# Running the mixture stage's ends inside the attentions on either side, and writing normalised rows straight into three routing records

### What does this kernel compute?

```python
x = _layernorm(x + _L0_attn_ref(x, ...))   # 16 heads of 8, rotary, causal
x = _layernorm(x + _L0_ffn_ref(x, ...))    # one expert of 8 per token
x = _layernorm(x + _L1_attn_ref(x, ...))   # window of 65 keys (0.7) and 25 global keys (0.3)
x = _layernorm(x + _L1_ffn_ref(x, ...))    # two experts of 8 per token, hidden 512

# _L0_ffn_ref
chosen = jnp.argmax(jnp.einsum('bsh,eh->bse', x, gate_w), axis=-1)
onehot = jax.nn.one_hot(chosen, gate_w.shape[0], dtype=x.dtype)
return x + jnp.einsum('bsef,bse->bsf', jnp.einsum('bsh,efh->bsef', x, expert_w), onehot)
```

### Which lines change?

- `F0`'s functions no longer run as a stage: they return single pieces (`prepare`, `step`, `back`, ...), and the attentions call a hook, `other(i, j, u)`, behind each unit of the unrolled iterations.
- In the last two iterations of the first attention (16 and 17) the hook runs the preparation of group 0 and its steps 0 to 3 (0 to 4 on DVE). Group 0's first transposes are released by the first four normalised tiles and stand in iteration 16.
- In iteration -1 of the second attention (its preparation of batch 0) the hook runs steps 1 to 7 of the last group; that group's transposes back, residual, statistics and normalisation stand in iterations 0 and 1.
- To have the banks for this, the mixture's tokens and gates move from banks 0 and 1 to 2 and 3, and its last transposes back go to bank 7. The last two weight stores move behind the start of the second attention on SyncE.
- ACT writes the normalised rows of the second attention for both choices into the record `xs`, in one instruction of twice the columns; the buffer `x_b` and the DMA copy from it fall away. There are three records, the third in the memory of `x_b`; `layernorm` waits until the record's rows of three pairs before are sent.

```diff
+
 def ring_of(i):
 
-    return i // 2 % 2
+    return (i // 2 - 2) % RINGS
 
 
 def sent_before(i):
 
-    return 128 * ((i // 2 - 2) // 2)
+    return 128 * ((i // 2 - 2) // RINGS)
 
...
@@ -326,7 +333,7 @@
 
         def round_rt():
             bank_read("rt", i, p, th)
-            pe.wait_ge(L.xs_in, 16 * (i - 2))
+            pe.wait_ge(L.x_out, 2 * (i - 2))
             for a in range(4):
                 m = turn(T.mi[1][:, a * P:(a + 1) * P], T.xs[ring_of(i)][:, 0, a, 0:D])
...
@@ -453,6 +460,8 @@
 
         if th.first:
             round_xt(0, 0)
+        if isinstance(i, int):
+            other(i, -1, 0)
         for j in range(4):
             for u in range(L.units):
                 if th.scores:
...
         def layernorm():
             act.wait_ge(L.rstd, L.deviation_steps * (fin + 1))
+            at = i + 2 - i % 2
+            if fin == 0:
+                for stored in T.parts_out:
+                    act.wait_ge(stored, 8 * GROUPS)
+            wait(act, L.sent[ring_of(at)], sent_before(at))
             for tau in range(2):
-                act.activation(W.x_next[:, 2 * fin + tau:2 * fin + tau + 1, :], T.r[:, tau:tau + 1, :], ACT.Identity,
+                act.activation(T.xs[ring_of(at)][:, :, 2 * (fin % 2) + tau, 0:D],
+                               T.r[:, tau:tau + 1, :].to_broadcast([P, 2, D]), ACT.Identity,
                                scale=T.rs2[:, tau:tau + 1], bias=T.shift[:, tau:tau + 1]).then_inc(L.x_out, 1)
 
         if th.first:
             keep_xt(0)
...
@@ -1048,17 +1075,6 @@
         elif th.turn_x:
             sp.wait_ge(L.xt_done, i + 1)
             load(i + 2, p)
-        def gather_pair():
-
-            sp.wait_ge(L.x_out, 2 * (i - 2))
-            if i == 4:
-                for stored in T.parts_out:
-                    sp.wait_ge(stored, 8 * GROUPS)
-            wait(sp, L.sent[ring_of(i)], sent_before(i))
-            for choice in range(2):
-                sp.dma_start(T.xs[ring_of(i)][:, choice, :, 0:D],
-                             W.x_next[:, 2 * (i - 4):2 * (i - 2), :]).then_inc(L.xs_in, 16)
-
         def spread_queries():
 
...
-                for h in range(2):
-                    load_weights(g + 1, 1 - p, h)
-
-    def epilogue():
+    def last_stored():
         for h in range(2):
             store_weights(GROUPS - 1, (GROUPS - 1) % 2, h)
 
-    groups(prologue, body, epilogue)
+    for g in range(2):
+        for h in range(2):
+            load_weights(g, g, h)
+    sp.dma_start(W.x_rows[E * REGION:XR_ROWS, :], W.pads[E * BLOCK:(E + SPARE) * BLOCK, :]).then_inc(M.spare_in, 16)
+    for g in range(1, GROUPS):
+        for h in range(2):
+            store_weights(g - 1, (g - 1) % 2, h)
+        if has_next(g):
+            for h in range(2):
+                load_weights(g + 1, (g + 1) % 2, h)
+    return last_stored
 
 
...
+def bank_back(T, g):
+
+    return T.gb[0] if g == GROUPS - 1 else T.fm[0]
 
...
-    def prologue():
-        for part in range(3):
-            prepare(0, 0, part)
-        for e in range(2):
-            spread_gates(pe, M, T, 0, 0, e)
...
+    def step(g, e):
+        p = g % 2
+        if e + 2 < E:
+            spread_gates(pe, M, T, g, p, e + 2)
+        elif has_next(g):
+            spread_gates(pe, M, T, g + 1, 1 - p, e + 2 - E)
+        if e == 0:
+            wait(pe, M.yt_kept, g - 1)
+        pe.wait_ge(M.xm_done, E * g + e + 1)
+        pe.matmul(T.yb[p][:, :], W.expert[:, e * D:(e + 1) * D], T.xm[e % 4], start=e == 0,
+                  stop=e == E - 1).then_inc(M.y_done, 1)
+        if e in (0, 1, 4) and has_next(g):
+            prepare(g + 1, 1 - p, (0, 1, 4).index(e))
+        if e == 2 and has_last(g):
+            back(g - 1)
+
+    work = Tensors()
...
-        T.yb, T.gb = bank[4:6], bank[6:8]
-        T.xs = [sb(f"xs{q}", [P, 2, 4, XW]) for q in range(2)]
+        T.fm, T.gb, T.yb = [bank[2], bank[3]], [bank[7], bank[6]], [bank[5], bank[4]]
+        xs = [sb(f"xs{q}", [P, 2, 4, XW]) for q in range(2)]
+        T.xs = [x.ap() for x in xs] + [x_b.ap().rearrange("p a d -> p (a d)")[:, 0:8 * XW].rearrange(
+            "p (c a w) -> p c a w", c=2, a=4)]
...
-            attention_pe(pe, L0, T, W0)
-            pe.wait_ge(L0.exp_done, 3 * 4 * B)
+            mixture = one_expert_pe(pe, F0, T, V0, x_b, L0.x_out)
+            last = GROUPS - 1
+
+            def beside_first(i, j, u):
+                if (i, j, u) == (B, 3, 0):
+                    pe.wait_ge(L0.red_done, 3 * 4 * B)
+                    pe.wait_ge(const_in, n_const)
+                    pe.wait_ge(once, 11)
+                    mixture.prepare(0, 0, 0)
+                if (i, j, u) == (B, 3, 2):
+                    mixture.prepare(0, 0, 1)
+                if (i, j, u) == (B + 1, 0, 1):
+                    mixture.prepare(0, 0, 2)
+                    pe.wait_ge(L0.exp_done, 3 * 4 * B)
+                    for e in range(2):
+                        spread_gates(pe, F0, T, 0, 0, e)
+                if (i, j, u) == (B + 1, 0, 2):
+                    mixture.step(0, 0)
+                if (i, j, u) == (B + 1, 1, 0):
+                    mixture.step(0, 1)
+                if (i, j, u) == (B + 1, 1, 1):
+                    mixture.step(0, 2)
+                if (i, j, u) == (B + 1, 2, 0):
+                    mixture.step(0, 3)
+
+            def beside_second(i, j, u):
+                if (i, j, u) == (-1, -1, 0):
+                    mixture.step(last, 1)
+                if (i, j, u) == (-1, 0, 0):
+                    mixture.step(last, 2)
+                if (i, j, u) == (-1, 1, 0):
+                    mixture.step(last, 3)
+                if (i, j, u) == (-1, 1, 1):
+                    mixture.step(last, 4)
+                if (i, j, u) == (-1, 1, 2):
+                    mixture.step(last, 5)
+                if (i, j, u) == (-1, 2, 0):
+                    mixture.step(last, 6)
+                if (i, j, u) == (-1, 2, 1):
+                    mixture.step(last, 7)
+                if (i, j, u) == (-1, 3, 2):
+                    pe.wait_ge(F0.r_done, last)
+                    pe.wait_ge(F0.gt_kept, GROUPS)
+                if (i, j, u) == (0, 0, 3):
+                    mixture.back(last)
+                if (i, j, u) == (1, -1, 0):
+                    pe.wait_ge(zeroed, 14)
+                    pe.wait_ge(F0.r_done, GROUPS)
+
+            attention_pe(pe, L0, T, W0, beside_first)
+            for e in range(4, E):
+                mixture.step(0, e)
+            for g in range(1, last):
+                for e in range(E):
+                    mixture.step(g, e)
             pe.wait_ge(L0.r_done, B)
-            pe.wait_ge(L0.red_done, 3 * 4 * B)
-            pe.wait_ge(const_in, n_const)
-            pe.wait_ge(once, 11)
-            one_expert_pe(pe, F0, T, V0, x_b, L0.x_out)
-            pe.wait_ge(zeroed, 14)
-            pe.wait_ge(F0.r_done, GROUPS)
-            pe.wait_ge(F0.gt_kept, GROUPS)
-            attention_pe(pe, L1, T, W1)
+            pe.wait_ge(L0.on_done, B)
+            mixture.step(last, 0)
+            attention_pe(pe, L1, T, W1, beside_second)
...
+            def beside_first(i, j, u):
+                if (i, j, u) == (B, 3, 2):
+                    mixture.keep_tokens(0, 0)
+                if (i, j, u) == (B + 1, 0, 1):
+                    act.wait_ge(zeroed, 11)
+                    mixture.keep_gates(0, 0)
+                if (i, j, u) == (B + 1, 0, 2):
+                    mixture.keep_tokens(1, 1)
+
+            def beside_second(i, j, u):
+                if (i, j, u) == (0, -1, 0):
+                    mixture.keep_outputs(last, 1)
+                    mixture.normalise(last - 1)
+                if (i, j, u) == (1, -1, 0):
+                    act.wait_ge(F0.back_done, GROUPS)
+                    act.wait_ge(F0.lo_done, 2 * GROUPS)
+                if (i, j, u) == (1, 0, 3):
+                    mixture.normalise(last)
+
+            attention_act(act, L0, T, W0, beside_first)
             act.wait_ge(L0.pv_done, 4 * B)
-            act.wait_ge(zeroed, 11)
-            one_expert_act(act, F0, T, V0, x_a)
-            act.wait_ge(F0.back_done, GROUPS)
-            attention_act(act, L1, T, W1)
+            for g in range(last):
+                p = g % 2
+                if g > 0:
+                    mixture.keep_tokens(g + 1, 1 - p)
+                for h in range(2):
+                    mixture.upper_weights(g, p, h)
+                mixture.keep_gates(g + 1, 1 - p)
+                if g > 0:
+                    mixture.normalise(g - 1)
+                mixture.keep_outputs(g, p)
+            for h in range(2):
+                mixture.upper_weights(last, 1, h)
+            attention_act(act, L1, T, W1, beside_second)
...
+            def beside_first(i, j, u):
+                if (i, j, u) == (B, 3, 2):
+                    dve.wait_ge(const_in, n_const)
+                    mixture.route(0)
+                if (i, j, u) == (B + 1, 0, 1):
+                    dve.wait_ge(L0.pv_done, 4 * B)
```

(123 more changed lines are left out.)

91 lines of the change are left out of this document (41 added, 50 removed).

### What did one profiled run look like?

The page is one execution under the profiler, slowest core; times in us unless marked ns, Lnnn a source line. Parts: engine busy times, 40 slices in busy tenths (PEclk is TensorE's granted clock), DMA queues, the critical chain, the costliest instruction groups (busy, mean ns, idle before and its releaser), DMA issues. The chain is left out here.

```text
span 1071.8 us, 26595 instructions
## 1 busy us (share of the span) xinstructions
PE 929.1 (87%) x7176; PEld 706.4 (66%) x7176; DVE 767.5 (72%) x3527; ACT 578.8 (54%) x1234; POOL 668.3 (62%) x1412
## 2 busy tenths in 40 slices
PE   2999999999988997799999999999988329999940
PEld 1777777777755553677787777777776318888830
DVE  3788888888855776467777877788783328888846
ACT  2466666666642342355555566555653117777724
POOL 4466666766651343166768888888886524666665
PEclk9899999999997998599999999999996559999975
DMA  6121112121104333021111121221211177777727
GB/s 187 29 48 34 46 31 51 26 51 26 43 12 168 118 128 128 22 48 26 48 27 54 41 75 39 59 56 38 60 39 34 50 229 236 242 233 250 234 65 210
DMA packets 69196, 94.88 MB, mean 89 GB/s; under 512 B 13560, under 2 KB 42360, under 8 KB 68928
## 3 DMA queue, kind: packets, MB, share of 16 engines
q1 hardware_dynamic: 58864, 79.90, 25.7%
q0 software_dynamic: 4992, 10.30, 2.8%
q10 hardware_dynamic: 5232, 3.42, 1.2%
HBM read 49.22 MB, written 24.77 MB: 69 GB/s over the span
## 5 line engine op out<-in xcount | busy, mean ns | idle before, releaser
L569 ACT ACTIVATE p<-bank 128x512 f32<-128x512 f32 (+2 forms) x384 | 215.5, 566 | 188.9 <-PE bank L409 98.3
L721 DVE CUSTOM_DVE_ANT_0 bank<-bank,causal 128x128 f32<-128x128 f32 (+1 forms) x512 | 169.8, 388 | 57.3 <-PE bank L381 40.3
L721 DVE CUSTOM_DVE_ANT_0 bank<-bank,band 128x160 f32<-128x160 f32 x512 | 156.4, 347 | 73.2 <-PE bank L377 72.0
L953 POOL TENSOR_SCALAR_AFFINE_SELECT p<-p 128x380 f32<-128x380 f32 (+1 forms) x256 | 146.9, 603 | 51.4 <-ACT p L569 50.3
L721 DVE DVE_READ_ACCUMULATOR2_ANT nm<- 128x1 f32 x1024 | 145.7, 142 | 0.0
L1734 POOL DMA_INDIRECT y_rows<-p,later x92 | 100.0, 1087 | 72.2 <-DVE p L1687 50.9
L934 POOL TENSOR_SCALAR_AFFINE_SELECT p<-p 128x256 f32<-128x256 f32 (+1 forms) x192 | 90.7, 484 | 69.6 <-ACT p L569 64.9
L377 PE MATMUL bank<-ks,qs 128*128 128x186 f32 x512 | 117.1, 313 | 4.4 <-DVE nm L729 4.3
L409 PE MATMUL bank<-qs,ks 128*128 128x160 f32 x512 | 101.5, 302 | 0.0
L377 PEld LDWEIGHTS bank<-ks,qs 128*128 128x128 f32 x512 | 80.6, 199 | 30.9 <-issue 18.8
L1627 ACT ACTIVATE p<-bank,wb 128x512 f32<-128x512 f32 x92 | 63.6, 691 | 38.7 <-PE bank L1558 36.8
(11 more groups left out here) (216 smaller groups left out, 2322.9 us busy)
## 6 DMA issues: line engine op xcount, KB each, us to landing
qs<-parts SPq DMA_DIRECT2D x46, 512.0 KB, 5.3
qs<-qf SPq DMA_DIRECT2D x88, 128.0 KB, 2.4
later<-xr SPq DMA_DIRECT2D x23, 260.0 KB, 3.7
qs<-later SPq DMA_DIRECT2D x40, 128.0 KB, 2.4
parts<-xs SPq DMA_DIRECT2D x8, 512.0 KB, 2.8
xs<-x_b SPq DMA_DIRECT2D x16, 256.0 KB, 2.9
p<-in_w SPq DMA_DIRECT2D x12, 256.0 KB, 3.4
xin<-in_x SPq DMA_DIRECT2D x16, 128.0 KB, 2.1
```

Source lines behind the costliest of these rows:

```text
L569: act.activation(pb[:, :, :].rearrange("p u c -> p (u c)")[:, lo:lo + cols], bank[:, 0:cols], ACT.Exp, scale=SCALE).then_inc(L.exp_done, 1)
L721: return dve.tensor_tensor_reduce(at, at, mask, -1.0, -BIG, ALU.add, ALU.min, nm[:, item:item + 1])
L953: pool.affine_select(out=at, in_=at, compare_op=ALU.is_ge, fill=0.0, base=base, pattern=[[0, 4], [sign, hi - lo]], channel_multiplier=-sig ...
```

### How long did it take before?

| | |
|---|---|
| median of 3 runs | 1070.99 us (1069.17 to 1071.86) |
| the profiled execution's own time | 1073.57 us |
| its span | 1071.8 us |
| mean granted TensorE clock | 0.918 |
| busy over the span: PE, DVE, POOL, ACT | 87%, 72%, 62%, 54% |

### What was expected?

TensorE sets the pace on both sides of each seam; at the seams, single chains across in-order engines do. Gains 11 + 16 + 2.5 = 29.5 us give 1041.5, taken as 1042 us, range 1032 to 1055.

### What happened to the run time?

Run time went down by 1.5%.

| | before | after |
|---|---|---|
| median | 1072.51 us (7 runs) | 1058.46 us (7 runs) |
| lowest and highest | 1069.17, 1086.89 | 1057.69, 1068.54 |
| the profiled execution's own time | 1073.57 us | 1068.54 us |
| mean granted TensorE clock, profiled execution | 0.918 | 0.915 |

The ratio of after to before is 0.9854, with a 95% interval of 0.9812 to 0.9895: the change makes the kernel faster by about 14 us, or 1.5%, half of the 29.5 us forecast. The ratios here are taken over the fast runs of each comparison, so they are not quite the quotients of the medians beside them.

A forecast was written before the change was run, and what follows sets the result against it.

The forecast's parts named there:

- the first seam: First attention into mixture: four expert steps in the attention's tail lengthen it 5 us; 11 of 16.3 us gained.
- the second seam: Last mixture group to second attention's first scores: preparation and way back overlap other work; 16 of 22 us gained.
- The end: Routing chain of the last pair: without the 2.9 us copy from x_b into the record, 2.5 us come back.
- The warning of the other side: Both seams: in-order mixture steps hold up attention, sent-row waits stall ScalarE 2 us every second iteration; 1075 us, slower 0.03.

### Why was the prediction wrong in size and right in direction?

It was forecast that overlapping the mixture stage with both attentions and writing the routed rows directly saves 11 us at the first seam, 16 us at the second and 2.5 us at the end, together 29.5 us and 1042 us in all (1032 to 1055). Measured were 1058.5 us against 1072.5 us, a ratio of 0.9854 (0.9812 to 0.9895). The direction held; the size was half, and outside the range. Added up from the stretches between landmarks of the traces, the gains are 0.8 us at the first seam, 11.3 us at the second and 3.5 us at the routing's end, and 1.0 us is lost behind it: 14.6 us, against 14.1 us between the medians.

**The main cause of the faster time** is the second seam. The last group's way back to normalised rows no longer stands ahead of the next attention, and seven expert steps run beside the preparation of its first batch. With that overlap alone undone the kernel took 1075.4 us and its ratio to before was 0.996 (0.9919 to 1.0002), 0.0106 or 11.4 us above that of the changed kernel; the stretch from the mixture's first transposes back to the first normalisation of the second attention was 154.9 us without the overlap (mean of four traces) and 143.6 us with it (mean of three). No run separates the two parts of the overlap, or the higher clock that comes with it (0.79 in place of 0.57 from 418 to 450 us). The mechanism was forecast right and mis-sized: 16 us against 11.3. The first scores start 13.1 us earlier across that seam (94.9 us, mean of the same four traces, against 81.8, of the three); the estimate of 16 let the work be stretched "a little". The wait behind the last expert step did shrink by more than 16 us, from 21.9 us (420.4 to 442.3) to 4.4 (420.3 to 424.7). But that step itself came 4.1 us later, counted from the first transposes back (73.2 us before, 77.3 after). In the trace ScalarE's copies of the last outputs and weights stand ahead of its copy of the first turned batch (TensorE idles 1.05 us there), and the queries' parts, ready at 413.2 and 415.4 us, are turned at 417.4 and 419.8, behind expert steps. With three of the steps moved behind those transposes the scores came another 2.3 us earlier. The first normalisation came hardly earlier for it (142.8 us, against 143.1 to 144.1).

**The step that failed** is the first seam's. The prediction let four expert steps fill the gaps of the attention's tail and lengthen it by only 5 us, what doesn't fit in the gaps, so that 11 of 16.3 us remain. That counts the work and leaves out its order. The tail is one chain: normalised values, their transposes, a copy, the output projection, the residual. Expert steps put in front of its links hold up the chain, and through it the steps that follow. The last values were ready at 316.4 us and turned at 321.7; the projection's end came 13.8 us after the last values' matmuls (312.5 to 326.3), where it had been 5.5 us (315.6 to 321.1). That is a lengthening of 8.3 us, not of 5. VectorE waited 6.2 us for the projection ahead of its next product, TensorE then 1.9 and 1.3 us for VectorE. After the first of these waits the granted clock averaged 0.66 from 330 to 340 us (0.50 is 1.2 GHz, 1.00 is 2.4 GHz), so that the steps that followed ran partly at the lower level. Between the projection and the end of expert step 3, where the forecast had nothing left of 16.3 us, 3.3 us remained; and from there to the mixture's first transposes back it took 13.5 us where it had been 9.8. Together: 8.3 us lost, 13.0 gained, 3.7 lost, 1.0 us gained in these two traces. The whole stretch, from the next to last residual of the attention to the mixture's first transposes back, was 34.4 us in the mean of three traces with this overlap and 35.2 in the mean of four without it: 0.8 us gained. With this overlap alone undone it was 35.4. With the same steps in another order, most of them behind the transposes and the projection, it was 27.3 us, 7.0 us shorter than in the changed kernel, with the clock at 1.00 from 330 to 340 us. So what was missing at this seam was, for 7.0 of some 10 us, order on the engines, with the waits and the lower clock that went with it. The time of that kernel, over four runs, does not show the gain: its ratio to before is 0.9854 (0.9791 to 0.9918). The Trainium skill, on the page "PSUM — Partial Sum Buffer", section "Engine vs sequencer instructions", says that the queues of ScalarE, VectorE and GpSimd are strict first-in-first-out and that matmuls start in program order; this trace agrees, with values ready for 5.3 us while a matmul that nothing in the chain needs runs first.

**The end** came out as forecast, 2.5 us net, but partly by luck. The copy of 2.9 us lay in the last pair's chain; from the last normalisation to the last send it took 25.1 us with it and 21.6 us without, 3.5 us against the 2.5 forecast. About 1 us of that is lost again in the last stage (205.1 us in place of 204.1), which the forecast did not have and whose cause stays open. With the records alone, both overlaps undone, the time did not move measurably: ratio 0.999 (0.995 to 1.003).

**The warning of the other side** named the right mechanism, steps waited for in order that hold up the attention's chain. The forecast took it for a rare case that costs both seams, rather than for a price on each. Its second half, a stall of ScalarE on sent rows in every second iteration, would lengthen the second attention by some 16 us; in the three further traces with the new records and the second overlap, where the clock fell for a shorter time, it took 337.5 to 342.8 us, against 340.6 and 349.2 before. The kernel with both overlaps undone has the same wait and took 340.0 us. The only idle time of ScalarE that the trace of the changed kernel has just before one of these writes is 4.5 us before the last, and it ends with GpSimd's shift, not with a send. There is no such stall.

### What carries over to other kernels?

Filling one stage's idle time with the next stage's work is worth what it doesn't delay: on engines that run in order, put the filler behind the links of the chain that is ending, not in front of them, and ask at each insertion what is already waiting behind it. Moving four steps by a few places, with no change of work, shortened this seam's stretch by 7.0 us, where the overlap itself had given about 1 us.

Where one execution scatters by more than the effect, compare stretches between landmarks of the traces, and take several traces of the same code: here they repeated within 0.7 us at the first seam, while the times of four runs of one kernel scattered by 14 us.

### What did the runs show of the hardware that was not expected?

The granted clock falls to half also while TensorE is nearly fully busy. From 750 to 770 us in the kernel after it was busy 19.3 us and the clock averaged 0.83, then 0.50 for 40 us. How long this lasts differs between executions: the second attention, from first to last normalisation, took 337.5 to 354.1 us over eight traces whose steady iterations have the same matmuls. This is the same in both kernels (340.6 and 349.2 us in two traces of the kernel before). What sets it off no run here isolates. The Trainium skill, on the page "TensorE: Matmul & The Clock Gate", section "Seeing it yourself", warns that clock events in traces have been seen to be unreliable and the clock to be stuck at a quarter of full speed for over 50 us; in this case the low stretch of 40 us is at half. Here the matmuls themselves agree with the granted clock: 118 from 770 to 790 us, with TensorE busy throughout, where the same trace has 186 from 740 to 760 us at full clock.
